# First stage by one pair of key-head pairs with maxima by small transpositions, and both latent paths as arms of one conditional

## What was changed

- A stage of layer 0 is now half a sample (one pair of the pairs of key heads), so there are 8 stages of 21 rows and 12 score tiles instead of 4 of 42 rows and 24. The rows of stage s+1 run beside the tiles of stage s.
- The first stack of keys, and half of that of the first sample's queries, are placed by TensorE with 0/1 matrices and copied out of PSUM; the others still pass through DRAM.
- The negated maxima go by seven transpositions of 128x3 into partitions 96 to 98 of PSUM and by one ScalarE copy into the stack; the DMA is gone.
- The projection of a pair of samples to the output is one group of matmuls, the mask test is split over VectorE and ScalarE, and some matmuls on constant data are added at the start.
- In layer 2 both ways are the arms of one conditional in one block.

```diff
-NR = NJ * PW // P
+NR = 7
+FILL = 256
 ROWS = NR * NKV
-UNITS = NT * NJ // 2
+STAGES = 2 * B
...
-EARLY_ROWS = 10
-ROWS_AT = {9: 3, 10: 4, 11: 3, 0: 4, 1: 4, 2: 3, 3: 4, 4: 4, 5: 4, 6: 4, 7: 4, 8: 1}
-OTHERS_AT = {1: [("den", -1, 0)], 2: [("turn", 1, 0), ("turn", 1, 1)], 3: [("kv", 3, 0)], 4: [("out", -1, 0)],
-             5: [("kv", 3, 1)], 8: [("kv", 3, 2)]}
-NEG_STEP = 9
+EARLY_ROWS = 8
+ROWS_AT = (2, 2, 2, 2, 2, 1, 2, 0, 2, 2, 2, 2)
+FIRST_ROWS_AT = (2, 2, 2, 2, 2, 1, 2, 0, 0, 2, 3, 3)
+EARLY_STEP = 8
...
+        def place_queries(pe):
+            pe.wait_ge(place_in, 32)
+            pe.wait_ge(q_lo, 1)
+            for j in range(2):
+                for h in range(2):
+                    for r in range(3):
+                        mm = pe.matmul(ps[:, PLACE_Q_BANKS[j], h * QW:(h + 1) * QW], place_q[:, r, j, h],
+                                       qp[:, r, columns(0)], start=(r == 0), stop=(r == 2))
+                mm.then_inc(q_place_mm, 1)
+        def place_keys(pe, c):
+            pe.wait_ge(split_done, c + 1)
+            if c == 2:
+                pe.wait_ge(k_place_act, 1)
+                pe.wait_ge(k_place_dve, 1)
+            for j in range(2):
+                for r in range(3):
+                    mm = pe.matmul(ps[:, PLACE_BANKS[c][j], 0:SC], place_k[:, r, j], k_piece[:, r, chunk(c)],
+                                   start=(r == 0), stop=(r == 2))
+            mm.then_inc(k_place_mm, 1)
...
+            keep_clock(pe, ps[:, ACC, 0:512], dense[:, 0:P], dense[:], 9)
             pe.wait_ge(loaded, 48)
             query_rows(pe, 0)
+            query_rows(pe, 1)
             pe.wait_ge(kv_loaded, 32)
-            for c in range(NKV):
-                kv_chunk(pe, 0, c, EARLY_KV[0][c])
-            pe.wait_ge(q_add, G)
-            query_rows(pe, 1)
+            kv_chunk(pe, 0, 0, FRONT[0])
+            place_queries(pe)
+            kv_chunk(pe, 0, 1, FRONT[1])
             pe.wait_ge(q_add, 2 * G)
-            for c in range(NKV):
-                kv_chunk(pe, 1, c, EARLY_KV[1][c])
+            pe.wait_ge(kv_read, 1)
+            keep_clock(pe, ps[:, FRONT[0], 0:512], dense[:, 0:P], dense[:], 1)
+            place_keys(pe, 0)
+            keep_clock(pe, ps[:, FRONT[0], 0:512], dense[:, 0:P], dense[:], 5)
+            place_keys(pe, 1)
+            kv_chunk(pe, 0, 2, FRONT[0])
+            pe.wait_ge(abs_done, 1)
+            pe.wait_ge(most_done, 1)
+            pe.wait_ge(q_place_act, 1)
+            pe.wait_ge(q_place_dve, 1)
+            for g in range(PAIRS):
+                mm = pe.matmul(ps[0:1, ACC, 0:1], mask_sum[:, g:g + 1], ones[:], start=(g == 0), stop=(g == PAIRS - 1))
+            mm.then_inc(flag_mm, 1)
             pe.wait_ge(kv_read, NKV)
-            pe.wait_ge(abs_done, 1)
-            pe.matmul(ps[0:1, ACC, 0:1], mask_sum[:], ones[:], start=True, stop=True).then_inc(flag_mm, 1)
             pe.wait_ge(flag_done, 1)
...
+        def key_copies(dve, c):
+            dve.wait_ge(k_place_mm, c + 1)
+            dve.tensor_scalar(ks[0][:, 1, chunk(c)], ps[0:MROWS, PLACE_BANKS[c][1], 0:SC], ones_rows[0:MROWS], None,
+                              ALU.add)\
+               .then_inc(k_place_dve, 1)
+        def key_casts(act, c):
+            act.wait_ge(k_place_mm, c + 1)
+            act.activation(ks[0][:, 0, chunk(c)], ps[0:MROWS, PLACE_BANKS[c][0], 0:SC], ACT.Identity,
+                           bias=ones_rows[0:MROWS])\
...
+        def place_neg(act, m, bank):
+            act.wait_ge(neg_mm, m + 1)
+            n, p = divmod(m, 2)
+            act.activation(q[n][SROWS:MROWS, p], ps[SROWS:MROWS, bank, :].bitcast(BF16)[:, 0:2 * PW], ACT.Copy)\
+               .then_inc(neg_in, 1)
...
+        def pe_stage(pe, s, with_mask):
+            b, p = divmod(s, 2)
+            par = b % 2
+            def scores(t):
                 at, n = tokens(t)
-                if t == 0 and pair == 0:
-                    pe.wait_ge(neg_in, 16 * (b + 1))
-                    pe.wait_ge(k_in[NKV - 1], 32 * (b + 1))
-                    if b == 0:
+                unit = NT * s + t
+                if t == 0:
+                    pe.wait_ge(neg_in, s + 1)
+                    if s == 0:
+                        pe.wait_ge(kv_read, 2 * NKV)
+                    if s == 1:
                         pe.wait_ge(ones_in, 32)
-                        pe.wait_ge(kv_read, 2 * NKV)
-                unit = UNITS * b + 2 * t + pair
                 if unit >= 2:
                     pe.wait_ge(probs_done, unit - 1)
-                bank = 2 * (unit % 2)
-                for i in range(2):
-                    out = ps[0:n, bank + i, 0:PW]
-                    mm = pe.matmul(out, ks[par][0:MROWS, 2 * pair + i, at], q[b][0:MROWS, 2 * pair + i], start=True,
+                for j in range(2):
+                    out = ps[0:n, 2 * (unit % 2) + j, 0:PW]
+                    mm = pe.matmul(out, ks[par][:, 2 * p + j, at], q[b][:, p, j * PW:(j + 1) * PW], start=True,
                                    stop=not with_mask)
                     if with_mask:
                         mm = pe.matmul(out, mask[mask_rows(b), b // 2, at], mask_sel[mask_rows(b)], start=False, stop=True)
                 mm.then_inc(score_mm, 1)
-            def values(n, t, which):
+            def values(m, t):
+                n, half = divmod(m, 2)
                 _, rows = tokens(t)
-                if t == 0:
+                unit = NT * m + t
+                if t == 0 and half == 0:
                     pe.wait_ge(vt_read, 2 * (n + 1))
                     if n > 0:
                         pe.wait_ge(acc_read, n)
-                pe.wait_ge(probs_done, UNITS * n + 2 * (t + 1))
-                for h in range(2):
-                    for j in range(NJ):
-                        lhs = vp[which][0:rows, t].rearrange("p k c -> p (k c)")[:, 64 * j + 16 * h:64 * j + 16 * h + 32]
-                        mm = pe.matmul(ps[32 * j:32 * j + 32, ACC, 0:QW], lhs, probs[t % 2][0:rows, j // 2, j % 2, h],
-                                       start=(t == 0 and h == 0), stop=(t == NT - 1), skip_group_check=True)
-                mm.then_inc(pv_mm, 2)
-            def rows(n, u, which, bank):
-                c, r = divmod(u, NR)
-                if r == 0:
-                    pe.wait_ge(k_in[c], 32 * (n + 1))
+                pe.wait_ge(probs_done, unit + 1)
+                for j in range(2):
+                    for h in range(2):
+                        c = 2 * j + h
+                        lhs = vp[n % 2][0:rows, t].rearrange("p k c -> p (k c)")[:, 64 * c + 16 * half:64 * c + 16 * half + 32]
+                        mm = pe.matmul(ps[32 * c:32 * c + 32, ACC, 0:QW], lhs, probs[unit % PROBS][0:rows, j, h],
+                                       start=(t == 0 and half == 0), stop=(t == NT - 1 and half == 1),
+                                       skip_group_check=True)
+                mm.then_inc(pv_mm, 1)
...
                     elif kind == "out":
-                        pe.wait_ge(norm_done, n + 1)
-                        first = natural(n)
+                        pe.wait_ge(norm_done, 2 * (n + 1))
                         for g in range(G):
-                            mm = pe.matmul(ps[first:first + L, bank, 0:E], o_n[:, g * L:(g + 1) * L], wo[:, g],
+                            mm = pe.matmul(ps[:, bank, 0:E], o_n[:, n, g].rearrange("p r l -> p (r l)"), wo[:, g],
                                            start=(g == 0), stop=(g == G - 1))
                         mm.then_inc(out_mm, 1)
                     elif kind == "neg":
                         if n == 0:
                             pe.wait_ge(identb_set, 1)
                         pe.wait_ge(chain, CHAIN * (n + 1))
-                        pe.transpose(ps[0:3 * NR, bank, :].bitcast(BF16)[:, 0:P], neg_piece[:].rearrange("p r n -> p (r n)"),
-                                     identb[:]).then_inc(neg_mm, 1)
+                        for i in range(NR):
+                            mm = pe.transpose(ps[SROWS:MROWS, bank, :].bitcast(BF16)[:, i * P:(i + 1) * P],
+                                              neg_piece[:, :, i], identb[:])
+                        mm.then_inc(neg_mm, 1)
...
+            for t in range(0, NT, 2):
+                if there("row", s):
+                    scores(t)
+                    scores(t + 1)
+                front(t, 0)
+                if t == 0 and there("row", s - 1):
+                    values(s - 1, NT - 2)
+                    values(s - 1, NT - 1)
+                if t > 0 and there("row", s):
+                    values(s, t - 2)
+                    values(s, t - 1)
+                front(t, 1)
+                lead_kv(t)
+                front(t + 1, 0)
+                front(t + 1, 1)
+                lead_kv(t + 1)
+        def pe_stages(pe):
+            plain = pe.value_load(flag[0:1, 0:1], min_val=0, max_val=1)
+            with pe.If(plain):
+                for s in range(-2, STAGES + 1):
```

(169 more changed lines are left out.)

585 lines of the change are left out of this document (265 added, 320 removed).

## What the kernel has to compute

```python
q = (hidden_state @ Wq + bq).reshape(b, l, KVH, GROUPS, HD).transpose(0, 2, 3, 1, 4)   # KVH 8, GROUPS 4, HD 8
k = (encoder_hidden_state @ Wk + bk).reshape(b, s, KVH, HD).transpose(0, 2, 1, 3)      # s = 1500
v = (encoder_hidden_state @ Wv + bv).reshape(b, s, KVH, HD).transpose(0, 2, 1, 3)
scores = jnp.einsum('bkgld,bksd->bkgls', q, k) / sqrt(HD) + encoder_attention_mask
attn = jax.nn.softmax(scores, axis=-1)
out = jnp.einsum('bkgls,bksd->bkgld', attn, v)
x = layernorm(out.reshape(b, l, H) @ Wo + bo + hidden_state)
```

## The kernel as it stood

| what | before |
| --- | --- |
| median of 3 runs | 468.98 us |
| the profiled execution's own time | 467.65 us |
| its span (slowest core, core 4) | 465.9 us |
| spans of all cores | 456.7 to 465.9 us |
| PE busy (TensorE) | 405.6 us, 87% |
| DVE busy (VectorE) | 240.0 us, 52% |
| ACT busy (ScalarE) | 191.2 us, 41% |
| POOL busy (GpSimd) | 70.4 us, 15% |

### Its profile

The page is one execution under the profiler, slowest core; times in us unless marked ns, Lnnn a source line. Parts: engine busy times, 40 slices in busy tenths (PEclk is TensorE's granted clock), DMA queues, the critical chain, the costliest instruction groups (busy, mean ns, idle before and its releaser), DMA issues. The chain is left out here.

```text
span 465.9 us, 7551 instructions; the slowest of 8 cores (456.7 to 465.9 us)
## 1 busy us (share of the span) xinstructions
PE 405.6 (87%) x2751; PEld 248.1 (53%) x2751; DVE 240.0 (52%) x525; ACT 191.2 (41%) x322; POOL 70.4 (15%) x100
## 2 busy tenths in 40 slices
PE   3949999999999999996999877899999669899883
PEld 2428655333333343332789755446656536689752
DVE  1428689676878874101569543155545200369541
ACT  1541016558556557883332122265554242431121
POOL 9215105003200000000105301110000010105300
PEclk9975699999999999997799978899999959999978
DMA  7949583624511100000889402111000000000000
GB/s 177 315 121 226 171 171 62 207 67 132 130 34 35 34 1 2 2 1 0 249 273 306 146 0 71 30 48 42 9 1 0 6 4 1 0 1 2 1 0 20
DMA packets 23242, 36.11 MB, mean 78 GB/s; under 512 B 6472, under 2 KB 17048, under 8 KB 22808
## 3 DMA queue, kind: packets, MB, share of 16 engines
q1 hardware_dynamic: 23198, 35.54, 27.3%
HBM read 29.91 MB, written 5.57 MB: 76 GB/s over the span
## 5 line engine op out<-in xcount | busy, mean ns | idle before, releaser
L698 DVE TENSOR_REDUCE part_max<-ps_a 128x1 f32<-128x500 f32 x168 | 103.8, 670 | 29.1 <-PE ps_a L575 27.8
L666 ACT ACTIVATE probs<-ps_a 128x896 f32<-128x896 f32 (+1 forms) x96 | 84.9, 915 | 40.0 <-PE ps_a L537 38.9
L575 PE MATMUL ps_a<-ks,q 96*128 96x500 bf16 (+1 forms) x192 | 65.1, 417 | 9.5 <-DMA ks<-k_scr 6.6
L537 PE MATMUL ps_a<-q,ks 99*128 99x448 bf16 (+1 forms) x192 | 51.2, 354 | 1.0 <-ACT probs L666 0.3
L556 PE MATMUL ps_a<-probs,vp 128*32 128x224 f32 (+1 forms) x768 | 46.3, 359 | 0.6 <-ACT probs L666 0.6
L575 PEld LDWEIGHTS ps_a<-ks,q 96*128 96x128 bf16 (+1 forms) x192 | 18.8, 117 | 40.2 <-DVE part_max L698 16.0
L2124 DVE CUSTOM_DVE_ANT_0 f_masked<-ps_c,f_mp 112x432 f32<-112x432 f32 x32 | 18.2, 605 | 30.7 <-PE ps_c L1976 30.7
L556 PEld LDWEIGHTS ps_a<-probs,vp 128*32 128x32 f32 (+1 forms) x768 | 20.0, 109 | 24.1 <-issue 16.2
L257 PE MATMUL ps_a<-ctx_t,wkv 128*128 128x500 f32 x48 | 26.3, 690 | 3.5 <-DMA ctx_t<-in_ctx_t 3.0
L120 PEld LDWEIGHTS ps_a<-wkv 128*128 128x128 f32 x104 | 25.2, 255 | 5.0 <-issue 2.8
L537 PEld LDWEIGHTS ps_a<-q,ks 99*128 99x128 bf16 (+1 forms) x192 | 16.2, 100 | 21.7 <-ACT probs L666 8.0
(11 more groups left out here) (297 smaller groups left out, 646.5 us busy)
## 6 DMA issues: line engine op xcount, KB each, us to landing
ctx_t<-in_ctx_t SPq DMA_DIRECT2D x3, 1500.0 KB, 11.6
ks<-k_scr SPq DMA_DIRECT2D x24, 187.5 KB, 3.5
kept_mlp_w<-in_mlp_w SPq DMA_DIRECT2D x2, 1024.0 KB, 9.3
k_scr<-k_piece SPq DMA_DIRECT2D x6, 281.2 KB, 4.0
ctx_t<-in_ctx_t SPq DMA_DIRECT2D x3, 500.0 KB, 7.1
mask<-in_mask SPq DMA_DIRECT2D x1, 1500.0 KB, 16.7
k_scr<-k_piece SPq DMA_DIRECT2D x8, 187.5 KB, 4.3
c_context<-in_ctx_t SPq DMA_DIRECT2D x4, 375.0 KB, 3.5
```

The costliest lines, as they stand in the source:

```text
L537: mm = pe.matmul(out, ks[par][0:MROWS, 2 * pair + i, at], q[b][0:MROWS, 2 * pair + i], start=True, stop=not with_mask)
L575: mm = pe.matmul(out, q[n][0:SROWS, j, cols], ks[which][0:SROWS, j, chunk(c)], start=True, stop=not with_mask)
L666: act.activation(probs[t % 2][0:n, pair].rearrange("p i h n -> p i (h n)"), ps[0:n, bank:bank + 2, 0:PW], ACT.Exp).then_inc(probs_done, 1)
L698: dve.tensor_reduce(part_max[:, r, c:c + 1], ps[:, bank, 0:SC], AX_X, ALU.max).then_inc(row_read, 1)
```

## Timing with the edit

The kernel now needs 4.5% less time.

The changed kernel takes 446.69 us (median of 4 runs, 444.44 to 448.23), the kernel before 467.62 us in the runs beside it (465.9 to 470.04). The ratio is 0.9545, 95% interval 0.9479 to 0.9611: 4.5% faster. In the profiled executions the slowest core is core 4 in both; its span is 445.3 us after and 465.9 us before.

A forecast was written before the change was run, and what follows sets the result against it. In layer 0's lead-in nothing overlaps; from the first exponential TensorE sets the pace. Layer 0 gains 27 - 16 = 11 us and layer 2 gains 3: 469 - 11 - 3 = 455 us, range 445 to 465 us.

The forecast's parts named there:

- The lead-in: Layer 0 before the first exponential: without the DRAM way and half the rows, it comes at 49 us, 27 us earlier.
- The 0.73 us: VectorE's time for one row in the lead-in, from six rows in 4.36 us; 29 rows were to take 21 us.
- The work moved under the tiles: Layer 0 after the first exponential: rows, keys and transpositions moved there cost 16 us, leaving layer 0 a gain of 11 us.
- Rows: Under layer 0's tiles: 23 more rows come later and cost 7 us.
- the 0.31 us a row: Cost under the tiles: 116 rows and three chunks of keys cost 40 us, a chunk being 1.2 us.
- Keys: Under layer 0's tiles: three more chunks of keys come later and cost 4 us.
- Transpositions: Under layer 0's tiles: 52 more small transpositions cost 5 us, an estimate.
- Layer 2: From its last sum to the next block's first instruction, 6.5 us: 3 us less without the block whose conditional isn't taken.
- The way to be slower: Layer 0: eight stages each wait openly, about 3 us, and TensorE's clock stays low in the lead-in: 475 us; slower 0.09.

## Afterwards

### Why the prediction was right in its direction and too low in its gain

Forecast were 455 us, 14 us less than before; measured were 446.7 us, 21 us less. **The main cause of the gain is the lead-in of layer 0**, the time before the first exponential, in which nothing of the attention overlaps: the first exponential comes 23.8 us earlier (51.4 us for 75.2 us, median of eight cores), and only 7.4 us of it are lost again under the tiles, that is from there to the end of sample 3, the last, while tiles of keys are multiplied and rows run beside them. Another 3.5 us come from layer 2. Together these are 19.9 of the 20.3 us between the median spans.

- **The lead-in, 27 us forecast, 23.8 us measured.** Right in its mechanism: fewer rows (a row is 128 queries times 500 keys and its maxima) stand before the first tile, and the first keys no longer go through DRAM. With 13 more rows put ahead of the first tile the first exponential came 8.5 us later, 0.65 us a row, and the time went from 0.9545 to 0.966 of that before. With the first keys back through DRAM it came 10.5 us later (0.9728); but that experiment has a second wait of 6 us which the kernel before did not have, as the halved stage has only seven rows to cover the second load. By the points in the traces the 23.8 us are 7.2 us up to the first row (31.5 to 24.3 us) and 16.6 us from there to the first exponential (43.7 to 27.1 us); 23 rows less at 0.65 us are 15.0 us of these, and 1.6 us stay open. So the rows are the larger share, and the way through DRAM cost about 7 us in the kernel before; this split is arithmetic on the points, as placing the keys in the kernel before, and nothing else, was not tried.
  - The forecast put the first row at 22 us (24.3 measured), and from there to the first exponential 29 rows at 0.73 us, 21 us, and 6 us for the rest. The 27 us came out (27.1) with luck: on core 4 the 29 rows took 18.0 us of VectorE and the rest 10.0 us. The 0.73 us were read from a stretch at 1.2 GHz, in which VectorE waited between groups of rows for TensorE; later, at 2.4 GHz, the kernel before took 0.59 us a row, as the line below shows.
- **The work moved under the tiles, 16 us forecast, 7.4 us measured. This is the term that was mis-sized.** It was put together from rows (7 us), keys (4 us) and transpositions (5 us).
  - What TensorE does there can be added up from the start of each instruction to that of the next, idle time apart (median of eight cores, before and after): rows and scores (queries times a tile of keys) together 73.0 and 76.2 us, keys 5.4 and 11.7, transpositions 0.5 and 3.4, the projection 5.6 and 1.8, the products with the values 43.2 and 42.6, idle time 5.3 and 4.7. The differences, 3.2 + 6.3 + 2.9 - 3.8 - 0.6 - 0.6, are the 7.4 us.
  - Rows: the 0.31 us a row came from dividing the extra time of the samples with rows, less the keys, by the number of rows, though transposes of the values and other work are in it too. Moving 13 rows alone changed this part by 3.2 us, 0.25 us a row. The change brings 23 rows, and yet rows and scores together grew by only 3.2 us, 0.14 us a row: in the second sample, with 42 rows before and after, the two became 0.9 us cheaper. Why they are cheaper in the new order no run isolates.
  - Keys: too low. A chunk takes TensorE 1.7 us (95.66 to 97.34 us on core 4) at 2.4 GHz, but the first one under the tiles falls into a stretch at 1.2 GHz and takes 3.4 us (54.79 to 58.19 us).
  - Transpositions: too high. Seven take 0.48 us from start to start, and 46 more, not 52, stand under the tiles.
  - The projection to the output was left out, though the diff shows it: one group of matmuls for two samples instead of one a sample takes two groups from under the tiles. With one a sample again this part grew by 3.1 us.
  - Idle time: in the windows of the third sample, below, TensorE is idle for 1.5 us before (34.80 less 33.28) and 0.5 us after (35.70 less 35.20), though 10 rows came in. Over all four samples the idle time fell by only 0.6 us.
- **Layer 2, 3 us forecast, 3.5 us measured.** The forecast gave all of it to the block that is skipped. With the two blocks put back the gap from layer 2's last sum to the first instruction of the MLP was 5.0 us, against 2.9 us in the changed kernel and 6.4 us before: the skipped block is 2.1 us. The other 1.4 us are missing on two cores of the kernel before and go with a second packet of the instruction queue on the other six; what causes them stays open.
- **The way to be slower (each stage waiting openly, the clock low).** The waits did not come about: with the maxima by DMA instead of small transpositions TensorE (core 1) waited 4.3 us for them in four stages, and with the transpositions no wait for maxima is among its waits under the tiles. The low clock did come in part. Core 4 was at 1.2 GHz from 28.0 to 55.3 us before, and after the change from 27.4 to 37.6 us and once more from 47.9 to 58.1 us, into the first tiles; TensorE had been busy for 3.5 of 6.0 us (22.0 to 28.0) ahead of the fall in the kernel before, and for 2.5 of 5.4 us (22.0 to 27.4) and 5.1 of 6.9 us (41.0 to 47.9) ahead of the two after the change. What the added matmuls on constant data bring to that was not tried, nor what the low clock costs in all.

VectorE's rows in the kernel before, core 4, at the full clock (11 rows in 6.53 us):

```profile
61.80 6.53 DVE L698 TENSOR_REDUCE part_max<-ps_a 128x1 f32<-128x500 f32 x11 [1.20 <-PE ps_a L575]
```

The windows (bounds us: length, busy us and instructions of PE, PEld, DVE, ACT, POOL, then clock, share of DMA and GB/s) of core 4, the low clock and the third sample, of the kernel before and then of the changed one:

```profile
28.00:55.30 27.30, 23.12 (x88) 17.60 (x89) 16.69 (x26) 2.90 (x2) 8.64 (x5) 0.50 0.72 199
...
154.20:189.00 34.80, 33.28 (x299) 13.23 (x297) 22.23 (x41) 21.64 (x27) 0.66 (x1) 1.00 0.04 8
```

```profile
27.40:37.60 10.20, 10.12 (x22) 3.03 (x22) 4.75 (x8) 1.37 (x3) 0.33 (x2) 0.50 0.74 157
...
47.90:58.10 10.20, 10.20 (x31) 4.14 (x30) 7.10 (x13) 1.77 (x3) 1.34 (x2) 0.50 0.70 162
...
135.50:171.20 35.70, 35.20 (x326) 16.56 (x324) 30.42 (x58) 22.78 (x28) 0.66 (x1) 1.00 0.16 34
```

The chunks of keys under the tiles of the changed kernel, core 4, in the low clock and after it:

```profile
54.79 3.57 PE L295 MATMUL ps_a<-ctx_t,wkv 128*128 128x500 f32 x4
...
95.66 1.84 PE L295 MATMUL ps_a<-ctx_t,wkv 128*128 128x500 f32 x4
```

### What to carry to other kernels

In a pipeline whose stages overlap, look at what the first stage has to do alone: the same row cost 0.65 us there, held by VectorE, and 0.25 us beside the tiles, held by TensorE, so smaller stages gained here although they added work to the engine that sets the pace. Price moved work by the engine that sets the pace where it lands, from start to start of its instructions, and read the diff for what it takes away on that engine; an average over a whole stage mixes in idle time and other work. A first operand that goes store, then load through DRAM can be worth building on chip once, even by matmuls with 0/1 matrices (10.5 us here), while the later ones may still go through DRAM behind other work. A smaller first stage also has less work to put before the next load: with seven rows instead of 14 a second wait of 6 us opened.

### What the runs showed of the hardware that was not expected

Changing on TensorE between matmuls over all 128 columns and the values' matmuls on four groups of 32 columns has a price. In the changed kernel (all cores, 60 to 195 us, from start to start) a matmul of a row takes 0.22 us ahead of another such matmul, of scores, or of a float32 matmul over all 128 columns, and 0.30 us ahead of values. So the price is not one of the change from bf16 to float32; entering the values costs about 0.1 us. And 8 passes of values take 0.52 us where 16 take 0.89 us, so two groups of 8 cost 0.15 us more than one of 16. Taking the same matmuls tile by tile instead of two tiles at a time moved the kernel from 0.9545 to 0.9841 of the time before. The Trainium skill, "TensorEngine Tiling (Array Packing)", section "Key Properties", says that changing the tiling mode drains the engine; the trace agrees, with 0.52 us for two rows ahead of values and 0.44 us ahead of scores.

A matmul of 448 columns follows the one before it by 0.19 us (four in 0.76 us at the full granted clock), with a weight load for each. The Trainium skill, "TensorE: Matmul & The Clock Gate", section "Back-to-back issue gap", gives N / 2.4 + 2.5 ns as the gap of an isolated matmul, which is 189 ns for 448 columns (an estimate from that page), and the trace agrees. For a stream of weight loads and matmuls the same section gives about 131 ns at 512 columns; the stream here is not that fast, and the measurement decides.
